# The last stage of a four-layer transformer kernel by halves of two sequences, with centring, residual, offsets and channel mixes as matmuls

## The edit

The sets of the state's columns are cut by halves of two sequences (128 tokens), not by value dimensions: a scan now covers one half, one set and one chunk, with the four value dimensions in one run of 512 columns, and needs the decays written four times. Steps from the summed state to the output exist once for each half (the last digit of a name, or the first of three for scans and products, is the half), and half 0's steps stand between half 1's. The own-value term, the residual stream and the gate's offsets go into the banks by matmuls that come ahead of the ones that wait; centring is a matmul with the identity less the head mean. The channel-mix products with the shifted rows become matmuls with weights that ScalarE scales beforehand, for the keys of both halves and the receptance of half 0; only half 1's receptance is still mixed on VectorE. A table load for the square root moves ahead. The pauses are taken out.

```diff
-PAUSES = {}
-for _n in range(5, 9):
-    PAUSES |= {f"pb{_n}": ("variance", TILES * _n + 1, 5), f"pc{_n}": ("rstd", TILES * _n + 1, 4), f"pd{_n}": (None, 0, 3)}
-PAUSES |= {"pa5": ("stream", 12, 8), "pa6": ("stream", 14, 8), "pa7": ("added", 14, 8), "pa8": ("recurrent_projected", 1, 8)}
-PAUSES |= {"pe7": ("hT_0", 8, 8), "pf7": ("late_in_psum", 1, 5), "pe8": ("hT_0", 18, 8)}
-PAUSES |= {"pg": ("scanned", 3, 8), "ph": ("scanned", 4, 8), "pi": (None, 0, 6), "pj": ("recurrent_out", 1, 4), "pk": (None, 0, 5), "pl": ("centred", 1, 8),
-           "pm": (None, 0, 4), "pn": ("roots", 1, 22)}
...
-l4 mx4 ru gx gp pg os0 ph os1 pi pj me pk va pl pm pn yp pa8 pb8 pc8 xt80 xt81 pd8 pe8 fk fr fv
+ws17 wt16 wy15 fo1 wa16 wt17 wy16 wa17 lt1 wy17 lv1 xt60 xt61 up20 up21 up22 up23 dn20 dn22 dn21 dn23 xt70 xt71 lo vx mx vp kp sp0 dx dc sp1 rt rx rp
+l4 mx4 gx gp ru oo0 os0 me0 oo1 va0 ye0 ye1 yp0 os1 me1 xt80 va1 fk0 yp1 fr0 fv0 xt81 fk1 fr1 fv1
...
-wt13 wq15 ws15 wn15 wq16 wt14 ws16 wn16 wt15 wq17 ws17 wn17 wt16 wt17 fo1 la6 lb60 lb61 he60 he61 la70 lb70 la71 he70 lb71 he71 sm p2 p0 x0 p1 a00 a01
-a02 a03 sc00 sc01 a10 a11 a12 a13 p4 rk rm01 sc11 rm11 sc10 rm10 ow oo ga ce cg gd la80 la81 lb80 he80 lb81 he81 s2 kr out
+wt13 wq15 ws15 wn15 wq16 wt14 ws16 wn16 wt15 wq17 ws17 wn17 wt16 wt17 fo1 la6 lb60 lb61 he60 he61 la70 la71 lb70 lb71 he70 he71 sm p2 p0 x0 p1 a00 a01
+a02 a03 a10 a11 a12 a13 sc000 sc001 sc010 sc011 rm001 p4 rm010 rk sc100 rm011 rm100 ow sc101 ga sc110 sc111 rm101 cg0 gd0 rm110 rm111 la80 lb80 he80
+cg1 gd1 la81 lb81 he81 s21 kr1 out0 out1
...
-we11 f34 wo10 we12 wo11 we13 wo12 we14 wo13 we15 wo14 we16 wo15 we17 wo16 wo17 lt1 he60 he61 ge20 ge21 ge22 ge23 he70 he71 te lt p3 ve ke dt ra0 ra1
-re l4 gt gw sq sr tt he80 he81 kr rr
+we11 f34 wo10 we12 wo11 we13 wo12 we14 wo13 we15 wo14 we16 wo15 we17 wo16 wo17 lt1 he60 he61 ge20 ge21 ge22 ge23 te he70 he71 lt mw00 mw01 mw10 mw11
+p3 ve ke dt ls0 mw20 ra0 rd00 ra1 rd01 re ls1 l4 mw21 mw30 rd10 rd11 gt ts ao0 gw sq0 sr0 mw31 ao1 sq1 sr1 he80 kr0 tt rr0 he81 kr1 rr1
...
+        state = state.rearrange("f (u a c r) -> f u a c r", u=TILES, a=SETS, c=DC)
...
+        keys_own, keys_before, receptance_own, receptance_before = (t.rearrange("f (k m) -> f k m", k=DC) for t in mixing_weights)
+        decay_runs = wT.rearrange("f (u c r) -> f u c r", u=TILES, c=DC)
...
+          ((B, F), (group[0], group[1])), ((group[0], group[2]), (group[3], A))]
+        variance_banks, output_banks = (group[0], group[3]), (C, B)
...
     settle()
     tensor(lora_own, first, lora_before, ALU.subtract).then_inc(done("lora_weights"), 1)
...
+    pool.wait_ge(done("wide_attended"), PAIRS)
+    for u in range(TILES):
...
+        activation(decay_runs[:, u, c].rearrange("f (d b t) -> f d b t", d=FOUR, t=SEQ)[:, :, :, 1:],
+                   of.unsqueeze(1).to_broadcast([P, FOUR, PER_TILE, SEQ - 1]), ACT.Exp, scale=-1.0).then_inc(done("decays"), 1)
...
+def later_states(u):
+    def step():
+        act.wait_ge(done("addends"), 4 * (u + 1))
+        activation(state[:, u].rearrange("p a c r -> p (a c r)")[:, SEQ::P], start_state[:, PER_TILE * u + 1], ACT.Copy).then_inc(done("later_states"), 1)
+    return step
...
+def mixing_weight(n, k):
+    out, weights, amount = ((keys_before, "l3_ffn_Wk", col("l3_ffn_maa_k", k)), (keys_own, "l3_ffn_Wk", unmixed[:, k:k + 1]),
+                            (receptance_before, "l3_ffn_Wr", col("l3_ffn_maa_r", k)), (receptance_own, "l3_ffn_Wr", unmixed[:, DC + k:DC + k + 1]))[n]
+    def step():
+        act.wait_ge(done("columns_made"), 1)
+        act.wait_ge(done("l3_square_loaded"), 16 * len(square_weights))
+        activation(out[:, k, :], w[weights][:, k, :], ACT.Identity, bias=0.0, scale=amount).then_inc(done("mixing_weights"), 1)
+    return step
+def recurrent_out(u):
+    def step():
+        act.wait_ge(done("state_out"), u + 1)
+        activation(of_half(attT, u), half(F, u).rearrange("f (a t) -> f a t", a=SETS), ACT.Copy).then_inc(done("recurrent_out"), 1)
+    return step
...
+def roots(u):
+    def step():
+        act.wait_ge(done("variances"), u + 1)
+        activation(root[:, u * P:(u + 1) * P], variance_banks[u][:, 0:P], ACT.Sqrt, bias=epsilon, scale=1.0).then_inc(done("roots"), 1)
+    return step
...
+        if n > LAST:
+            dve.wait_ge(done("recurrent_projected"), u + 1)
+        else:
             residual(r, u)
...
+        mark(nc.vector.bn_stats(stats[:, u, :], half(output_banks[u], 0) if n > LAST else tiles(stream[r % 3])[:, u, :]))
...
+def receptance_mixes():
+    of = slice(PER_TILE, MINE)
+    for c in BY_VECTOR_FIRST:
+        dve.wait_ge(done(f"hT_{c}"), TILES * (LAST + 2))
+        dve.wait_ge(done("row_before"), 2)
+        mark(difference(c, of))
+        settle()
+        mix_rows(xrT, "l3_ffn_maa_r", c, of).then_inc(done("channel_mix"), 1)
...
         if q == 0:
...
+        keys = of_half(kT3, u)[:, :, 0:P - 1].unsqueeze(1).to_broadcast([P, SETS, DC, P - 1])
+        tensor(state[:, u].rearrange("f a c (d t) -> f a c d t", d=FOUR)[:, :, :, q, 1:], group[q].rearrange("f (a c t) -> f a c t", a=SETS, c=DC)[:, :, :, 0:P - 1],
+               keys, ALU.mult).then_inc(done("addends"), 1)
...
+        run = state[:, u, a, c]
+        nc.vector.tensor_tensor_scan(run, decay_runs[:, u, c], run, 0.0, ALU.mult, ALU.add).then_inc(done("scanned"), 1)
...
+def gate_weighted(u):
+    def step():
+        dve.wait_ge(done("squares"), u + 1)
+        dve.wait_ge(done("gate_scaled"), 1)
+        mark(tensor(of_half(weighted, u), half(A, u).rearrange("f (a t) -> f a t", a=SETS), of_half(gate_scale, u), ALU.mult))
+    return step
+def gated(u):
+    def step():
         of = slice(u * P, (u + 1) * P)
+        dve.wait_ge(done("roots"), u + 1)
         mark(nc.vector.reciprocal(root[:, of], root[:, of]))
         settle()
-        mark(tensor(chunks(weighted)[:, :, of], chunks(weighted)[:, :, of], root[:, of].unsqueeze(1).to_broadcast([P, SETS, P]), ALU.mult))
-        settle()
-        tensor(chunks(attT)[:, :, of], chunks(weighted)[:, :, of], chunks(gate_offset)[:, :, of], ALU.add).then_inc(done("gated"), 1)
+        tensor(of_half(attT, u), of_half(weighted, u), root[:, of].unsqueeze(1).to_broadcast([P, SETS, P]), ALU.mult).then_inc(done("gated"), 1)
...
-        mark(stt(out=gate, in0=gate, scalar=1.0, in1=half(bank, 0), op0=ALU.add, op1=ALU.mult))
+        mark(stt(out=gate, in0=gate, scalar=1.0, in1=half(channel_value_banks[u], 0), op0=ALU.add, op1=ALU.mult))
...
+        stt(out=tiles(stream[1])[:, u, :], in0=gate, scalar=0.5, in1=half(output_banks[u], 0), op0=ALU.mult, op1=ALU.add).then_inc(done("output_made"), 1)
...
-def pause(after, value, transposes):
-    def step():
-        if after:
-            pe.wait_ge(done(after), value)
-        for n in range(transposes):
-            nc.tensor.transpose(group[3][:, 0:P], ident, ident)
-    return step
...
+                if u:
                     pe.wait_ge(done("addends"), q + 1)
...
-                last = matmul(half(group[q], c), select[rows_of, c, :], chunks(vT3)[rows_of, a, :], start=True, stop=True)
+                last = matmul(group[q].rearrange("f (a c t) -> f a c t", a=SETS, c=DC)[:, :, c, :], select[rows_of, c, :], of_half(vT3, u)[rows_of], start=True, stop=True)
...
+def own_out(u):
+    def step():
+        pe.wait_ge(done("own_values"), 1)
+        matmul(half(F, u), ident, of_half(attT, u), start=(u == 0), stop=False, skip_group_check=True)
+    return step
+def state_out(u):
+    def step():
+        pe.wait_ge(done("received"), 4 * u + 3)
+        pe.wait_ge(done("received_early"), 1)
+        for c in range(DC):
             for q in range(4):
+                last = matmul(half(F, u)[32 * q:32 * (q + 1), :], spread[:, c, 32 * q:32 * (q + 1)],
+                              state[:, u, :, c].rearrange("f a (d t) -> f a d t", d=FOUR)[:, :, q, :], start=False, stop=(c == DC - 1), skip_group_check=True)
+        last.then_inc(done("state_out"), 1)
+    return step
+def centred(u):
+    def step():
+        pe.wait_ge(done("less_mean"), 1)
+        pe.wait_ge(done("recurrent_out"), u + 1)
         for a in range(SETS):
+            for k in range(SETS):
+                last = matmul(half(A, u)[:, a * P:(a + 1) * P], less_mean if k == a else head_mean_negative, of_half(attT, u)[:, k], start=(k == 0), stop=(k == SETS - 1))
+        last.then_inc(done("centred"), 1)
+    return step
+def variances(u):
+    def step():
+        pe.wait_ge(done("squares"), u + 1)
+        pe.wait_ge(done("addends"), 2 * FOUR)
+        for a in range(SETS):
+            last = matmul(variance_banks[u][:, 0:P], head_mean, of_half(rate, u)[:, a], start=(a == 0), stop=(a == SETS - 1))
+        last.then_inc(done("variances"), 1)
+    return step
+def kept_and_offset(u):
+    def step():
+        pe.wait_ge(done("own_values"), 1)
+        pe.wait_ge(done("gate_offset"), 1)
+        matmul(half(output_banks[u], 0), ident, tiles(stream[2])[:, u, :], start=True, stop=False)
```

(115 more changed lines are left out.)

171 lines of the change are left out of this document (64 added, 107 removed).

## The computation

```python
xn = _ln(x, ln1_w, ln1_b)
sx = _token_shift(xn, state[:, i1])
xxx = jnp.tanh((xn + sx * maa_x) @ maa_w1).reshape(b, l, 5, 1, EXTRA_MAA)
xxx = jnp.matmul(xxx, maa_w2).reshape(b, l, 5, E)
x5 = xn[:, :, None] + sx[:, :, None] * (maa_stack + xxx)
w = jnp.exp(-jnp.exp(time_decay + jnp.tanh(x5[:, :, 1] @ decay_w1) @ decay_w2))
r, k, v = x5[:, :, 3] @ Wr.T, x5[:, :, 0] @ Wk.T, x5[:, :, 2] @ Wv.T   # 32 heads of 8
g = jax.nn.silu(x5[:, :, 4] @ Wg.T)
def step(s, rkvw):
    r_t, k_t, v_t, w_t = rkvw
    a = k_t[:, :, :, None] * v_t[:, :, None, :]
    out = jnp.einsum('bhk,bhkd->bhd', r_t, u * a + s)
    return (a + w_t[:, :, :, None] * s, out)
_, outs = jax.lax.scan(step, s0, xs)
att = ((a4 - m) * jax.lax.rsqrt(var + EPS)).reshape(b, l, E) * gn_w + gn_b   # m, var by head
x = x + att * g @ Wo.T
xn2 = _ln(x, ln2_w, ln2_b)
sx2 = _token_shift(xn2, state[:, i0])
xk, xr = xn2 + sx2 * ffn_maa_k, xn2 + sx2 * ffn_maa_r
rr = jax.nn.sigmoid(xr @ ffn_Wr.T)
kk = jnp.square(jax.nn.relu(xk @ ffn_Wk.T))
return x + rr * (kk @ ffn_Wv.T)
```

## Baseline

| what | value |
|---|---|
| measured time, median of 2 runs | 350.03 us (347.93 to 352.13) |
| profiled execution | 347.25 us |
| its span on the slowest core (core 6) | 345.5 us |
| spans of the eight cores | 338.2 to 345.5 us |
| TensorE matmuls busy | 298.9 us (87%) |
| VectorE busy | 156.3 us (45%) |
| ScalarE busy | 117.5 us (34%) |
| GpSimd busy | 44.9 us (13%) |
| mean granted TensorE clock of the cores | 0.975 to 0.990 |

### Profiler output for the unedited kernel

The page is one execution under the profiler, slowest core; times in us unless marked ns, Lnnn a source line. Parts: engine busy times, 40 slices in busy tenths (PEclk is TensorE's granted clock), DMA queues, the critical chain, the costliest instruction groups (busy, mean ns, idle before and its releaser), DMA issues.

```text
span 345.5 us, 6676 instructions; the slowest of 8 cores (338.2 to 345.5 us)
## 1 busy us (share of the span) xinstructions
PE 298.9 (87%) x2701; PEld 246.8 (71%) x2701; DVE 156.3 (45%) x376; ACT 117.5 (34%) x344; POOL 44.9 (13%) x84
## 2 busy tenths in 40 slices
PE   1998858989899798998899996989995996969886
PEld 1787746879778687986688865778864994737775
DVE  2457546340229833042444413444432114699574
ACT  0345423425125733604334421343431523510511
POOL 4060124020200010030000003000020100120110
PEclk9999998999999999999999998999999699998999
DMA  6998895131001227929221461080000000000001
GB/s 189 250 308 255 230 288 167 39 88 31 0 30 60 65 63 181 315 79 288 90 65 46 77 186 31 0 218 28 3 18 0 2 0 2 0 0 2 0 0 33
DMA packets 17183, 32.20 MB, mean 93 GB/s; under 512 B 3712, under 2 KB 5248, under 8 KB 16256
## 3 DMA queue, kind: packets, MB, share of 16 engines
q1 hardware_dynamic: 17008, 31.70, 32.3%
q10 hardware_dynamic: 144, 0.07, 0.1%
HBM read 31.49 MB, written 0.26 MB: 92 GB/s over the span
## 4 chain that ended last, share of the span: by engine, by line
PE 71%; DVE 11%; DMA 7%; ACT 3%; issue 3%; SPq 2%; POOL 2%; DVEq 0%; POOLq 0%
PE bank L1514 9%; PE bank L1499 8%; PE bank L1577 8%; PE bank L1381 7%; PE bank L1392 6%; DMA ring<-in_wv 4%; PE bank L1662 4%; PE bank L1497 3%; PE bank L1565 3%; DMA rows<-in_rows 3%; PE bank L1533 3%; PE bank L1621 2%; DVE first_weights L1011 1%; SPq L305 1%; ACT kv L676 1%
## 5 line engine op out<-in xcount | busy, mean ns | idle before, releaser
L1499 PE MATMUL bank<-ring,ctxT 128*128 128x256 f32 x128 | 33.3, 403 | 4.9 <-DMA ring<-in_wv 2.8
L837 DVE TENSOR_TENSOR stream<-bank,with_bias 128x256 f32<-128x256 f32 x16 | 6.6, 424 | 59.2 <-PE bank L1392 39.9
L1514 PE MATMUL bank<-hT,first_weights 128*128 128x256 f32 x128 | 32.9, 402 | 0.0
L1497 PE MATMUL bank<-ctxT,ring 128*128 128x256 f32 x128 | 30.3, 383 | 2.8 <-DVE front L930 1.6
L1577 PE MATMUL bank<-first_weights,front 128*128 128x256 f32 x128 | 30.7, 383 | 1.6 <-ACT front L700 1.6
L1499 PEld LDWEIGHTS bank<-ring,ctxT 128*128 128x128 f32 x128 | 24.7, 199 | 10.0 <-ACT kv L676 3.4
L1497 PEld LDWEIGHTS bank<-ctxT,ring 128*128 128x128 f32 x128 | 23.4, 190 | 6.6 <-DVE front L930 1.9
L1514 PEld LDWEIGHTS bank<-hT,first_weights 128*128 128x128 f32 x128 | 24.3, 198 | 4.2 <-issue 0.4
L1577 PEld LDWEIGHTS bank<-first_weights,front 128*128 128x128 f32 x128 | 23.3, 190 | 5.2 <-ACT front L700 2.6
L688 ACT ACTIVATE front<-bank,shift 128x65 f32<-128x65 f32 x64 | 19.3, 315 | 16.3 <-DVE shift L1047 16.3
L700 ACT ACTIVATE front<-bank 128x256 f32<-128x256 f32 x32 | 10.5, 381 | 40.1 <-PE bank L1565 40.1
(11 more groups left out here) (222 smaller groups left out, 533.1 us busy)
## 6 DMA issues: line engine op xcount, KB each, us to landing
ring<-in_wk SPq DMA_DIRECT2D x16, 256.0 KB, 5.9
ring<-in_wv SPq DMA_DIRECT2D x16, 256.0 KB, 7.6
first_weights<-in_wq SPq DMA_DIRECT2D x16, 256.0 KB, 4.1
first_weights<-in_wo SPq DMA_DIRECT2D x16, 256.0 KB, 7.2
first_weights<-in_l_w SPq DMA_DIRECT2D x2, 1024.0 KB, 14.3
second_weights<-in_l_mlp_w SPq DMA_DIRECT2D x2, 1024.0 KB, 10.7
second_weights<-in_l_w_fc SPq DMA_DIRECT2D x2, 1024.0 KB, 8.0
rows<-in_rows SPq DMA_DIRECT2D x1, 1024.0 KB, 10.6
```

Of the source, the lines that this page charges most:

```text
L1497: last = matmul(half(bank, part), weights[:, k, part * WIDE:(part + 1) * WIDE], in_order(k), start=(k == 0), stop=(k == DC - 1))
L1499: last = matmul(half(bank, part), context[:, k, part * P:(part + 1) * P], weights[:, k, :], start=(k == 0), stop=(k == DC - 1))
L1514: last = matmul(half(Q, e), wq[:, p, k, e * WIDE:(e + 1) * WIDE], h(k), start=(k == 0), stop=(k == DC - 1))
```

## A guess before measuring

The change was taken to act on the last 45 us, a chain of waits from VectorE's scans through one serial tail: 2.9 + 2.1 - 5.9 - 5.4 = -6.3 us, about -5.2 with clock, giving 344.8 us (8 in 10: 340.5 to 350.0).

## Timing with the edit

New time over old: 0.983, so faster.

| what | before | after |
|---|---|---|
| measured time, lowest of the runs | 347.00 us | 342.07 us |
| measured time, median of all runs | 353.5 us (10 runs) | 343.15 us (11 runs) |
| ratio after / before | | 0.983 (95% interval 0.979 to 0.987) |
| profiled execution | 347.25 us | 342.12 us |
| its span on the slowest core | 345.5 us (core 6) | 340.3 us (core 2) |

The ratio stands for about 6.0 us (4.6 to 7.4), taken on some 349 us.

A forecast was written before the change was run, and what follows sets the result against it.

The forecast's parts named there:

- the mark of 2%: Whole kernel: bound between forecast outcomes; faster by over 2% 0.38, within 2% 0.54, slower by over 2% 0.08.
- The first scan later by 2.9 us: Last layer's first scan: waits for decays at four times the length and late rates, moving from 302.6 to near 305.5.
- The scans' stretch longer by 2.1 us: First scan to last receptance product on VectorE: 17.0 us becomes 19.1, with one product more and half 0's steps in between.
- 5.9 us less from the last product to the projected rows: Last receptance product to first projected rows: 11.3 us becomes 5.4 for half 1 alone, with centring as matmuls.
- 5.4 us less from there to the end: First projected rows to last output operation: 12.4 us becomes about 7.0, with one half and no residual pass or key mix.
- One us lost to TensorE's clock: New tail's short matmuls, about 4 us: the lower clock would cost 4 more, of which 1 us is counted.
- The way to a slower kernel: Scans to end: 4 us of low clock and 4 us of VectorE stalls give about 352 us; slower by over 2%: 0.08.

## Afterwards

### Why the prediction was right, and which of its terms were off

The prediction was 344.8 us, about 5.2 less than before, with a range of 340.5 to 350.0. Measured were 343.15 us as a median and a ratio of 0.983 (0.979 to 0.987), about 6 us less; the mark of 2% lies inside that interval. Direction and size came out, but part of the fit is luck. The last layer gave 1.1 us less than forecast, and about 2 us came from outside it, for which the prediction had no term. The range was also wide enough to hold a kernel with no gain at all (349 us).

**The main cause.** The two halves take turns: half 0's way from the summed state to its projected rows runs beside half 1's scans and products, and after the last product only half 1's short chain is left. With exactly the same operations but the halves walking side by side, each waiting for the other, the last layer, from its first shifted difference to its last output operation, took 55.8 us at the full TensorE clock, which took filler transposes in TensorE's waits; in turn it took 50.3 without any. The kernel before needed 54.4, with fillers of its own, some of which stood ahead of real matmuls and cost 1.75 us on the way to the projected rows. The steps turned into matmuls are the lesser part: with the halves in turn and those steps on VectorE it took 51.7 us, 1.4 more, and it needed filler transposes for that too. Matmuls without the turns are a loss, 55.8 against 54.4, so the two do not add up to the gain of 4.1.

**The first scan later by 2.9 us: it was 2.25, and for another reason.** I had it wait for decays written at four times the length and for the rates behind half 1's spreads. The decays of the first scan were ready at 303.48 us, and the scan started at 303.75, when the last of the eight addends was made. VectorE's order now puts all eight ahead of it, and the second four waited 0.87 us for half 1's spreads (kernel after, core 2):

```profile
301.36 2.47 DVE L1176 TENSOR_TENSOR kv<-bank,kv 128x508 f32<-128x508 f32 x4 [0.87 <-PE bank L1748]
302.86 0.62 ACT L757 ACTIVATE kv<-kv 128x504 f32<-128x504 f32 x1
```

**The scans' stretch longer by 2.1 us: near.** It grew from 16.98 to 18.72 us, 1.74 more. About 0.5 of that is a collision of VectorE with GpSimd that I had not foreseen: with GpSimd's operation moved to ScalarE the stretch took 18.24.

**5.9 us less from the last product to the projected rows: mis-sized.** It was 4.2 less (11.32 to 7.10). I had added up 5.4 us for half 1 alone, without setting down the parts. The small matmuls cost more than counted: every fp32 matmul shows as two, so centring, four in the code, was 8 and took 1.13 us, the sum over the state 1.07, and the projection 1.13.

**5.4 us less from there to the end: mis-sized.** It was 3.8 less (12.43 to 8.62). Keys mixed by weights double the matmuls: 2.02 us for half 1 alone, as much as both halves took before. And TensorE's order put half 0's values ahead of half 1's transposes, which started 0.7 us after VectorE had made their input (331.61 to 332.31 us). The timeline of the kernel after, TensorE:

```profile
324.19 1.13 PE L1777 MATMUL bank<-kv 128*128 128x128 f32 x8 [0.59 <-ACT kv L800]
...
331.34 1.13 PE L1845 MATMUL bank<-ring,front 128*128 128x256 f32 x4
332.31 0.38 PE L1290 MATMUL bank<-ident,xn 128*128 128x128 f32 x2
```

**One us lost to TensorE's clock: it did not come, because its premise failed.** I reasoned that taking out the transposes that fill TensorE's waits, with TensorE waiting longer for VectorE, would cost clock. On the slowest core the granted clock stayed at 1.00 from the start of the layer to its end. The fear was sound for the kernel before: with its fillers taken out alone, the clock fell to 0.50 and the layer took 57.4 us instead of 54.4. What I missed is that the change gives TensorE real work in those waits: from 316 to 336 us it was busy for 17.8 of 20 us. With the halves in turn but the steps back on VectorE and no fillers it was busy for 1.2 of 4 us in the stretch at 320, the clock was 0.50, and the layer took 56.6 us; with fillers 51.7. The lower clock cost 4.9 us there. So the matmuls are worth 1.4 us by their own length and another 4.9 as work that keeps the clock up, unless fillers do that. The Trainium skill, "TensorE: Matmul & The Clock Gate", section "What's actually happening", says that a hardware monitor sets the clock to one of two levels by how busy TensorE has lately been. By that rule real matmuls and fillers count alike, and these runs agree: 1.00 where either filled the waits, 0.50 where neither did.

**The total.** The terms gave 6.3 us less for the layer, or 5.2 with the clock; it measured 4.1. The measured time fell by 6: the mean span of a core fell by 5.2 us, of which about 1.1 lies outside the layer and was not located, and the slowest core lies about 1 us closer to the mean (347.2 against 344.1 before, 341.0 against 338.9 after). I had no term for either.

**The way to a slower kernel**, clock low from the scans on and stalls between the halves, did not come in the kernel itself. A low clock did come with the halves side by side and no fillers: 60.2 us for the layer.

### What to carry to other kernels

When a serial tail follows a stretch that another engine bounds, cut the batch so that one part's tail lies beside the other part's bounded stretch. Here undoing the turns cost 5.5 us, and undoing the cheaper operations 1.4. Judge steps moved to TensorE, and fillers taken out, by the granted clock of the stretches behind them as well as by their own length. When an experiment lowers the clock, run it again with the gaps filled before a structure is blamed: at face value 56.6 us said that halves bring nothing, and at the full clock the same halves took 51.7, against 54.4 before.

### What the runs showed of the hardware

VectorE and GpSimd slow each other. In the kernel after, two scans beside GpSimd's making of the offsets:

```profile
315.90 3.13 DVE L1187 TENSOR_TENSOR_SCAN kv<-kv 128x512 f32<-128x512 f32 x2
316.06 1.89 POOL L547 TENSOR_TENSOR front<-kv,group_halved 128x512 f32<-128x512 f32 x1 [6.03 <-DVE kv L1163]
```

With the offsets on ScalarE the same two scans took 2.33 us. With the serial steps on VectorE the same GpSimd operation began ahead of a scan instead of behind one. It then took 1.04 us, as it did before the change beside an idle VectorE, and the one scan took 1.95 us where the next took 1.21:

```profile
316.97 1.04 POOL L547 TENSOR_TENSOR front<-kv,group_halved 128x512 f32<-128x512 f32 x1 [6.04 <-DVE kv L1176]
317.14 1.95 DVE L1200 TENSOR_TENSOR_SCAN kv<-kv 128x512 f32<-128x512 f32 x1
319.32 1.21 DVE L1200 TENSOR_TENSOR_SCAN kv<-kv 128x512 f32<-128x512 f32 x1
```

So the one that came first kept its own time and the other lost about what was left of it. The Trainium skill, "SBUF — State Buffer", section "SBUF: two separate sides", says that a VectorE operation with two inputs in SBUF and a GpSimd operation that reads SBUF take a shared pair of ports for the whole instruction, and that the later one waits. The traces agree: in the kernel after, one scan, then the GpSimd operation, then the other scan make about 1.2 + 1.04 + 1.2 = 3.4 us one after another, near the 3.13 measured, and both engines lose about 0.8 us. Taking the collision away did not pay: the last product came 0.48 us sooner, but the offsets came later, and the layer took 51.67 us instead of 50.30.

TensorE's clock fell after short waits. In the kernel before without fillers, on core 0, TensorE was busy for 2.9 of the 8 us from 322 to 330 us, with no single wait longer than 2.65 us; after them the granted clock was 0.63 and then 0.50. In the kernel before itself a wait of 2.76 us, up to 311.14 us, was followed by 0.62. In the kernel after TensorE's longest wait between the layer's first scan and its end was 0.85 us, and the clock stayed at 1.00.
